# Four chained graph layers on one core: edges converted by GpSimd's DMA, small steps cut into pieces, new instruction orders

**Profiler page.** How to read it: one execution, slowest core, us unless ns; L and a number is a source line. 1 busy time by engine, 2 the same in 40 slices (tenths; PEclk the granted TensorE clock), 3 DMA queues, 4 the chain that set the end, 5 groups by cost and what they waited for, 6 DMA issues and landing times.

```text
span 1103.0 us, 16049 instructions
## 1 busy us (share of the span) xinstructions
PE 959.7 (87%) x5024; PEld 613.6 (56%) x5024; DVE 944.8 (86%) x2710; ACT 885.0 (80%) x1876; POOL 96.1 (9%) x138
## 2 busy tenths in 40 slices
PE   4677898989989898998989898998989799898875
PEld 3453655656565565656566565656556465655443
DVE  5396989899898989999898989989898998988543
ACT  3477897979889797979889797988979798887643
POOL 0101010010001010100101011010101100000000
PEclk8678999999999999999999999999999999999989
DMA  2101111020111102011111102011110201101000
GB/s 89 50 37 48 39 48 48 11 86 11 39 49 48 49 11 87 10 41 47 48 49 48 50 10 79 18 40 49 48 49 10 87 1 40 48 1 48 1 10 10
DMA packets 34028, 43.92 MB, mean 40 GB/s; under 512 B 1040, under 2 KB 17424, under 8 KB 33936
## 3 DMA queue, kind: packets, MB, share of 16 engines
q1 hardware_dynamic: 25488, 38.61, 11.1%
q10 hardware_dynamic: 8448, 4.20, 1.3%
HBM read 38.61 MB, written 4.19 MB: 39 GB/s over the span
## 4 chain that ended last, share of the span: by engine, by line
PE 47%; DVE 36%; ACT 7%; issue 6%; POOL 3%; DMA 0%; DVEq 0%; ACTq 0%; SPq 0%; POOLq 0%
DVE probs L611 9%; PE l_bank L879 6%; DVE probs L625 6%; PE x_bank L968 5%; PE a_bank L911 4%; DVE sess L781 3%; PE r_bank L1029 3%; DVE sess L774 3%; PE n_bank L1029 2%; PE n_bank L1044 2%; ACT hn L367 2%; PE n_bank L1047 2%; PE l_bank L934 2%; PE r_bank L1032 2%; PE h_bank L1032 2%
## 5 line engine op out<-in xcount | busy, mean ns | idle before, releaser
L625 DVE SCALAR_TENSOR_TENSOR probs<-spread,s_lift,probs 128x512 f32<-128x512 f32 x320 | 232.9, 746 | 1.8
L611 DVE CUSTOM_DVE_ANT_0 probs<-spread,mask 128x512 f32<-128x512 f32 x320 | 211.9, 684 | 3.4 <-ACT spread L427 3.1
L443 ACT ACTIVATE pT<-l_bank 128x512 f32<-128x512 f32 x256 | 153.7, 600 | 40.9 <-PE l_bank L879 40.9
L435 ACT ACTIVATE probs<-probs,shift_p 128x512 f32<-128x512 f32 x256 | 185.0, 723 | 1.0 <-DVE probs L625 1.0
L879 PEld LDWEIGHTS l_bank<-ident,probs 128*128 128x128 f32 x1024 | 123.8, 144 | 78.8 <-issue 40.5
L879 PE MATMUL l_bank<-ident,probs 128*128 128x128 f32 x1024 | 155.0, 277 | 10.0 <-ACT probs L435 9.1
L349 POOL TENSOR_TENSOR rstd<-var_eps,power 128x4 f32<-128x4 f32 x64 | 72.8, 1137 | 961.0 <-DVE var_eps L605 636.3
L367 ACT ACTIVATE hn<-x,shift,rstd 128x128 f32<-128x128 f32 x192 | 79.4, 498 | 34.6 <-POOL shift L351 34.6
L934 PE MATMUL l_bank<-hT,dst_rep 128*128 128x512 f32 x128 | 72.1, 646 | 12.9 <-ACT pT L443 11.0
L427 ACT ACTIVATE spread<-l_bank 128x512 f32<-128x512 f32 x64 | 38.4, 600 | 42.2 <-PE l_bank L934 42.2
L1015 PE MATMUL y_bank<-hn,sess 128*128 128x128 f32 x512 | 64.3, 279 | 8.3 <-DVE sess L781 8.3
(11 more groups left out here) (174 smaller groups left out, 2010.0 us busy)
## 6 DMA issues: line engine op xcount, KB each, us to landing
adj_i<-in_adj SPq DMA_DIRECT2D x16, 1024.0 KB, 5.1
adjt_i<-in_adj_t SPq DMA_DIRECT2D x16, 1024.0 KB, 5.5
xin<-in_x SPq DMA_DIRECT2D x16, 256.0 KB, 2.9
out<-out_sb ACTq DMA_DIRECT2D x16, 256.0 KB, 4.8
weights_sb<-in_weights SPq DMA_DIRECT2D x1, 840.0 KB, 4.6
```

Source lines behind the costliest of these rows:

```text
L435: s.activation(row, row, ACT.Exp, bias=shift_p[:, head, c:c + 1], accum_out=den[:, head, c:c + 1]).then_inc(probs_ready, 1)
L443: s.activation(pT[:, head - 1, :, c * P:(c + 1) * P], l_banks[unit % 2][:, :].rearrange("p (j i) -> p j i", j=C), ACT.Copy).then_inc(pT_co ...
L611: chain.link(v.tensor_tensor_reduce(out=row, in0=spread_row, in1=mask, scale=1.0 / LIFT, scalar=-3e38, op0=ALU.subtract, op1=ALU.max, accu ...
L625: v.scalar_tensor_tensor(row, spread_row, source, row, ALU.min, ALU.subtract, reverse1=True).then_inc(ready, 1)
```

**Timings so far.**

| what | before |
|---|---|
| median of 3 runs | 1114.03 us |
| the profiled execution | 1104.81 us |
| its span | 1103.0 us |
| TensorE busy | 959.7 us (87%) |
| VectorE busy | 944.8 us (86%) |
| ScalarE busy | 885.0 us (80%) |
| GpSimd busy | 96.1 us (9%) |
| mean granted clock of TensorE | 0.968 |

**Computes.**

```python
h = relu(layernorm(x)); x = x + L0(h, adj)   # attention, one head
h = relu(layernorm(x)); x = x + L1(h, adj)   # attention, four heads
h = relu(layernorm(x)); x = x + L2(h, adj)   # four edge kinds, sigmoid
h = relu(layernorm(x)); x = x + L3(h, adj)   # gated graph net, three rounds

# L0 (L1 the same for each head, with adj == 1):
e = leaky_relu(s1[:, :, None] + s2[:, None, :]); att = softmax(where(adj == 0, -inf, e)); out = att @ Wh
# L2: alpha = sigmoid(e_k where adj == k, for k = 1..4); out = alpha @ h + bias
# L3: A = (adj != 0); three times: aggr = A.T @ (h @ weight[i]); h = gru_cell(aggr, h)
```

**Patch.** The sign step on ScalarE is gone: a DMA issued by GpSimd reads the adjacency a second time from HBM and converts it to fp32r on the way. It waits in GpSimd's list for the last aggregation of the graph two before, and the steps of the norms stand in the same list. The load of the next adjacency no longer waits for the edges.

Each norm's statistics become three steps of VectorE (stats, aggr, mean), whose order against other steps is free, and its four normalized chunks four steps of ScalarE. The shift becomes three steps (top, below, max), which are placed between the first subtractions of the logits; these no longer wait for the shift, the exponential does. The products of layers 0 and 1 and the small steps around the denominators, x2 and the state are steps of their own too. All tables of orders are new.

```diff
-L_STEPS = (["stats1", "norm1", "count", "rows1", "mask1", "dst1", "edges", "values1"]
-           + [f"n{c}" for c in range(4)] + ["max1", "dst2"]
+L_STEPS = (["stats1", "aggr1", "mean1"] + [f"norm1_{c}" for c in range(4)] + ["count", "rows1", "mask1", "dst1", "edges", "values1"]
+           + [f"n{c}" for c in range(4)] + ["dst2"]
            + [step for n in range(16)
-              for step in [f"v{n}"] + [f"q{n - 1}"] * (n > 0) + [f"dst{n // 4 + 3}"] * (n in (2, 6))
-              + [f"n{n + 4}"] * (n < 12) + [f"max{n // 4 + 2}"] * (n in (3, 7, 11))] + ["q15"])
+              for step in [f"below{n // 4 + 1}"] * (n % 4 == 1) + [f"v{n}"] + [f"top{n // 4 + 1}"] * (n % 4 == 0)
+              + [f"max{n // 4 + 1}"] * (n % 4 == 1) + [f"q{n - 1}"] * (n > 0) + [f"dst{n // 4 + 3}"] * (n in (2, 6))
+              + [f"n{n + 4}"] * (n < 12)] + ["q15"])
...
 BEGIN = (
...
 WHEN = {
...
-                    sp.wait_ge(edges_ready, p.before().count(1, 1))
                 sp.dma_start(adj_i[:], rows(adj, p.graph)).then_inc(adj_loaded, 16)
...
             def step_of(p, step):
-                if step[:5] == "stats":
-                    deviation(p, int(step[5]))
+                if step == "edges":
+                    if p.before(2).exists():
+                        pool.wait_ge(agg_ready, p.before(2).count(LAYERS, LAYERS))
+                    g.dma_start(edges[:, p.graph % 2, :, :], rows(adj, p.graph)).then_inc(edges_loaded[p.graph % 2], 16)
+                if step[:4] == "mean":
+                    deviation(p, int(step[4]))
...
-            def norm(p, n, rows):
-                act.wait_ge(ln_ready[n], p.count(1, 1))
-                for c in range(C):
-                    last = s.activation(hn[n][:, c, :], rows[:, c, :], ACT.Relu, bias=shift[n][:, c:c + 1],
-                                        scale=rstd[n][:, c:c + 1])
-                last.then_inc(hn_ready[n], 1)
+            def norm(p, n, c, rows):
+                if c == 0:
+                    act.wait_ge(ln_ready[n], p.count(1, 1))
+                s.activation(hn[n][:, c, :], rows[:, c, :], ACT.Relu, bias=shift[n][:, c:c + 1],
+                             scale=rstd[n][:, c:c + 1]).then_inc(hn_ready[n], 1)
...
-                elif step == "edges":
-                    act.wait_ge(adj_loaded, p.count(16, 16))
-                    if p.before(2).exists():
-                        act.wait_ge(agg_ready, p.before(2).count(LAYERS, LAYERS))
-                    s.activation(edges[:, p.graph % 2, :, :], adj_i[:, :, :], ACT.Sign).then_inc(edges_ready, 1)
...
                 elif step[0] == "v" and step[1:].isdigit():
                     unit = int(step[1:])
                     head, c = unit // C + 1, unit % C
+                    if c == 0:
+                        act.wait_ge(shift_ready, p.count(H1, head))
                     act.wait_ge(logits_ready, p.count(UNITS, unit + 1))
...
-            def sums(p, n, rows, chain, scale=None):
+            def sums(n, rows, chain):
                 for c in range(C):
                     last = v.bn_stats(stats[n][:, c, :], rows[:, c, :])
-                chain.own(last)
+                chain.link(last)
+
+            def moments_of(n, chain):
+                chain.wait()
                 for c in range(C):
                     last = v.bn_aggr(moments[n][:, c, :], stats[n][:, c, :])
-                chain.own(last)
+                chain.link(last)
+
+            def deviation_of(n, chain):
+                chain.wait()
                 v.tensor_scalar(minus_mean[n][:, :], moments[n][:, :, 0], -1.0, None, ALU.mult)
...
-            def shifts(head, chain, ready):
+            def shift_part(p, head, part):
                 k = min(head, 1)
-                chain.wait()
-                chain.link(v.tensor_scalar(empty[k][:, :], rmax[:, head, :], -2.0, -MASK, ALU.mult, ALU.add))
-                chain.own(v.scalar_tensor_tensor(above[k][:, :], rmax[:, head, :], -1.0, s1_lift[:, head, :],
-                                                 ALU.mult, ALU.add))
-                chain.own(v.scalar_tensor_tensor(below[k][:, :], rmax[:, head, :], -SLOPE, empty[k][:, :], ALU.mult,
-                                                 ALU.max))
-                v.tensor_tensor(shift_p[:, head, :], above[k][:, :], below[k][:, :], ALU.min).then_inc(ready, 1)
+                heads, nth = (1, 1) if head == 0 else (H1, head)
+                if part == "top":
+                    dve.wait_ge(max_ready[k], p.count(heads, nth))
+                    v.scalar_tensor_tensor(above[k][:, :], rmax[:, head, :], -1.0, s1_lift[:, head, :], ALU.mult, ALU.add)
+                    v.tensor_scalar(empty[k][:, :], rmax[:, head, :], -2.0, -MASK, ALU.mult,
+                                    ALU.add).then_inc(shift_step[k], 1)
+                elif part == "below":
+                    dve.wait_ge(shift_step[k], p.count(2 * heads, 2 * nth - 1))
+                    v.scalar_tensor_tensor(below[k][:, :], rmax[:, head, :], -SLOPE, empty[k][:, :], ALU.mult,
+                                           ALU.max).then_inc(shift_step[k], 1)
+                else:
+                    dve.wait_ge(shift_step[k], p.count(2 * heads, 2 * nth))
+                    v.tensor_tensor(shift_p[:, head, :], above[k][:, :], below[k][:, :],
+                                    ALU.min).then_inc(shift_ready if head else shift0_ready, 1)
...
                 elif step == "mix":
                     dve.wait_ge(n_ready, p.count(LAYERS, n))
-                    cc.own(v.scalar_tensor_tensor(n_t[:, :], z_t[:, :], -1.0, n_t[:, :], ALU.add, ALU.mult))
+                    cc.link(v.scalar_tensor_tensor(n_t[:, :], z_t[:, :], -1.0, n_t[:, :], ALU.add, ALU.mult))
+                elif step == "state":
+                    cc.wait()
                     v.scalar_tensor_tensor(state[:, layer % 2, :], keep[:, :], 0.5, n_t[:, :], ALU.mult,
                                            ALU.subtract).then_inc(state_ready, 1)
```

More of the change, by code:

```diff
@@ L20 @@
 PLAIN = 1024.0
-A_STEPS = (["stats0", "norm0", "rows0", "mask0", "dst0", "src0", "values0"] + [f"m{c}" for c in range(4)] + ["max0"]
-           + ["u0", "u1", "t0", "u2", "t1", "u3", "t2", "t3", "sum0", "x1"])
-L_STEPS = (["stats1", "norm1", "count", "rows1", "mask1", "dst1", "edges", "values1"]
-           + [f"n{c}" for c in range(4)] + ["max1", "dst2"]
+A_STEPS = (["stats0", "aggr0", "mean0"] + [f"norm0_{c}" for c in range(4)] + ["rows0", "mask0", "dst0", "src0", "values0"] + [f"m{c}" for c in range(4)]
+           + ["u0", "top0", "u1", "t0", "below0", "u2", "t1", "max0", "u3", "t2", "t3", "den0", "rden0"] + [f"sum0_{c}" for c in range(4)] + ["x1"])
@@ L27 @@
+L_STEPS = (["stats1", "aggr1", "mean1"] + [f"norm1_{c}" for c in range(4)] + ["count", "rows1", "mask1", "dst1", "edges", "values1"]
+           + [f"n{c}" for c in range(4)] + ["dst2"]
            + [step for n in range(16)
-              for step in [f"v{n}"] + [f"q{n - 1}"] * (n > 0) + [f"dst{n // 4 + 3}"] * (n in (2, 6))
-              + [f"n{n + 4}"] * (n < 12) + [f"max{n // 4 + 2}"] * (n in (3, 7, 11))] + ["q15"])
-B_STEPS = (["sum", "x2", "stats2", "norm2", "rows2"] + [f"z{n}" for n in range(4)] + ["kinds"]
-           + [f"s{n}" for n in range(4)] + [f"w{n}" for n in range(4)] + ["x3", "stats3", "norm3", "rows3"])
@@ L32 @@
-GATES = (("split", "agg", "hidden_r", "hidden_n", "joint_r", "joint_n", "hidden_z", "joint_z", "mix", "turn"),
-         ("hidden_r", "agg", "hidden_n", "joint_r", "joint_n", "hidden_z", "joint_z", "mix", "turn"))
+              for step in [f"below{n // 4 + 1}"] * (n % 4 == 1) + [f"v{n}"] + [f"top{n // 4 + 1}"] * (n % 4 == 0)
+              + [f"max{n // 4 + 1}"] * (n % 4 == 1) + [f"q{n - 1}"] * (n > 0) + [f"dst{n // 4 + 3}"] * (n in (2, 6))
+              + [f"n{n + 4}"] * (n < 12)] + ["q15"])
@@ new lines @@
+B_STEPS = ([f"sum1_{j}" for j in range(4)] + ["den1", "scaled", "x2", "stats2", "aggr2", "mean2"]
+           + [f"norm2_{c}" for c in range(4)] + ["rows2"] + [f"z{n}" for n in range(4)] + ["kinds"]
+           + [f"s{n}" for n in range(4)] + [f"w{n}" for n in range(4)] + ["x3", "stats3", "aggr3", "mean3"]
+           + [f"norm3_{c}" for c in range(4)] + ["rows3"])
+GATES = (("split", "agg", "hidden_r", "hidden_n", "joint_r", "joint_n", "hidden_z", "joint_z", "mix", "state", "turn"),
+         ("hidden_r", "agg", "hidden_n", "joint_r", "joint_n", "hidden_z", "joint_z", "mix", "state", "turn"))
@@ L41 @@
 BEGIN = (
[L42 to L49, removed]
+    (210, 36600, 43889, 50589, 57239, 63948, 70640, 77287, 83959, 90649, 97352, 104043, 110749, 117465,
+     124183, 130846),
+    (29886, 37293, 43994, 50643, 57343, 64040, 70693, 77371, 84058, 90756, 97444, 104161, 110859, 117593,
+     124259, 130946),
+    (30810, 37527, 44198, 50896, 57582, 64228, 70907, 77580, 84306, 90977, 97717, 104385, 111132, 117800,
+     124474, 131235),
+    (31001, 37693, 44340, 51047, 57740, 64397, 71070, 77773, 84470, 91161, 97863, 104586, 111286, 117954,
+     124665, 131398),
```

(185 more changed lines are left out.)

**Effect.** The kernel now needs 3.4% less time.

The changed kernel takes 1074.73 us (median of 4 runs, 1074.52 to 1075.21) against 1112.67 us for the kernel before in the same runs: ratio 0.9664, 95% interval 0.9628 to 0.9701, about 38 us less. The profiled executions differ by less, 1103.0 to 1073.4 us of span, since the one of before was among its fastest: its runs near 1105 us have a mean granted clock of TensorE of 0.969 of full speed, those from 1112 us on mostly one of 0.959 to 0.962, while the four of the changed kernel have 0.972 to 0.974.

What follows compares the result with a forecast made beforehand. It took VectorE and TensorE as the two bounds of the steady part. From 1114 us it took off 13 us for waits behind ScalarE and 6 us for small steps, filling and draining: 1095 us, range 1062 to 1126 us.

Steps and rivals of the forecast that it cites:

- the main term: VectorE's waits behind ScalarE: an emptier ScalarE and finer steps should remove about a third of some 40 us, 13 us.
- What remains to be won is idle time.: In the steady part, 400 to 468 us, about 5.7 us of 68 idle on VectorE, and part of filling and draining.
- takes no work from VectorE or TensorE: The change leaves the work of VectorE and TensorE as it was and takes only the sign step, 30.4 us, from ScalarE.
- VectorE's waits for its own small steps vanish behind other work ... 6 us: These waits, together with pieces of products and norms letting critical steps go ahead in filling and draining, give 6 us.
- VectorE's waits for ScalarE, of which a third of 40 us should go, 13 us: Three waits, 21.5 us between 300 and 900 us, some 40 us over the span; about a third goes, 13 us.
- The way to the other side: GpSimd's new DMA holds up the norms, 2 us for each of 16 graphs: 1146 us; slower by over 1%: 0.20.
- The second read of the adjacency: 1 MB more for each graph from HBM, on DMA engines busy only 0.14 of the time.

**Why the prediction was wrong.**

It forecast 19 us less (1095 us) where the change brought 38 us (1074.7 against 1112.7 us, ratio 0.9664): the direction was right, the size was half, and the main term had the wrong cause.

**The main cause** is that VectorE no longer waits between the small dependent steps of each softmax's shift. With the shift alone put back in one piece, the changed kernel took 1106.9 us, 32.2 us more, at the same granted clock of TensorE (0.973 against 0.972); that is as much as 85% of the gain. There are 80 shifts of four steps on 128x4 elements. In one piece, a step that waits for the step just ahead starts 0.19 to 0.20 us after it, and where the two are independent, 0.07 us after it. Placed between the subtractions, all four are followed after 0.07 us in most places: start to start they take 26.1 us in all instead of 50.1, and 53.4 us with the shift put back. Those 27.3 us are most of the 31.3 us by which that run's span grew. VectorE's busy time fell from 944.8 to 915.3 us with the same 2710 instructions, and its idle time stayed at 158 us; with the shift put back it was busy 937.6 us, so that 22.3 us of the fall are the shift's and 7.2 us belong to the other new pieces and orders.

**"What remains to be won is idle time."** This step failed. The idle time of VectorE did not change in sum (158.2 and 158.1 us); what was won lies in its busy time. The sum hides two moves: with the shift in one piece and 1.9 us more of ScalarE for each graph, the new orders left VectorE idle for 175.2 us, 17 us more than before; without that load it was 167.1 us, and with the shift spread 158.1. The prediction took the busy time as fixed, since the change "takes no work from VectorE or TensorE", and so put no price on the waits between dependent steps beyond the idle time that they show. Their price lay mostly in the busy column, as overlap lost between one step and the next; only the starts in order of time show it.

**"VectorE's waits for its own small steps vanish behind other work ... 6 us"**, together with the pieces of norms and products. The mechanism was named, and its size was wrong by a factor of five: 32.2 us for the shift alone. Most of that could be estimated from the trace of before: three waits in each of 80 shifts, each 0.125 us dearer than no wait, are 80 * 3 * 0.125 = 30 us; start to start 24.0 us of it were saved.

The Trainium skill, page "VectorE: DVE Perf Modes", section "The DRAIN you can't avoid", says that the next operation does not start before the pipeline is empty, that one which is not held starts earlier, and that in a row of eight copies a semaphore between them costs nothing extra. The trace of this case agrees with the earlier start (0.07 us behind a step of 0.16 us). It disagrees on the semaphore for steps this small: 0.19 to 0.20 us from start to start with a wait for the step just ahead, 0.07 us without one. The measurement decides.

**VectorE's waits for ScalarE, of which a third of 40 us should go, 13 us.** The three waits that were counted did fall, from 21.5 us between 300 and 900 us to at most 10.2, but VectorE then waited elsewhere, 18.5 us for a transpose of TensorE and 12.2 us for a gate of ScalarE in the same stretch. ScalarE's relief is a real but smaller term that shows only in the new order. An unused copy of 1.9 us for each graph added to the changed kernel cost 14.7 us; with the shift in one piece the same copy cost 10.1 us (1106.9 to 1117.0). So the size of 13 us was near the mark, and so was the way: the copy raised VectorE's idle time from 158.1 to 166.9 us, and its longest wait, for a gate of ScalarE, grew by as much (37.3 to 46.1 us). What the forecast lacked here is that the new orders add idle time of their own. In the old order the edges by DMA brought 2.5 us alone.

**The sum that the runs give**, part by part: the changed kernel with both the shift in one piece and the copy on ScalarE, that is the new orders with the smaller pieces alone, took 1117.0 us, about 4 us over before (ratio 1.0046); without the copy 1106.9, 10.1 us less; with the shift spread 1074.7, 32.2 us less. Taken in the other order the shift is worth 27.6 us (1117.0 to 1089.4) and the copy 14.7. The copy stands in for the sign step, but at another place in ScalarE's list. The orders are needed all the same: spread around the first subtraction in the old order the shift brought 9.8 us, joined there with the edges by DMA nothing (1111.5 us), and in three pieces in the old order it cost 80 us, as the exponentials came too late. So the orders are no cause of their own; they let the two others count.

**The way to the other side**, GpSimd's new DMA holding up the norms, did not come about in the changed kernel: ScalarE's waits for GpSimd fell from 39.1 to 26.0 us. The second read of the adjacency found room, as forecast: the DMA engines' busy share in the stretch from 400 to 468 us rose from 0.14 to 0.23, and a load of the edges landed 5.7 us after its issue. The Trainium skill, page "DMA: Bandwidth & Descriptors", section "Anatomy of one DMA — SWDGE (gpsimd) path", gives a fixed 2.0 us and the bytes at 436 GB/s, an estimate of 4.4 us for 1 MiB; the trace has 5.7 us, for a load that also converts.

**Left open**: how the 4 us of loss divide between the orders and the pieces of norms and products, and why the edges by DMA took the gain of the shift away in the old order. There VectorE stayed as little busy as with the shift alone (936.1 and 935.4 us) but idled 174.8 us instead of 162.7, and ScalarE waited 42.6 us for GpSimd's part of the norms instead of 32.6. That looks like the way to the other side that the prediction feared, but no run tests it. TensorE's granted clock from 300 to 900 us was 0.98 there, 0.99 with the shift alone and 1.00 in the changed kernel; that is an observation, and no run took the clock apart from the rest. Open too is the difference between the 38 us of the medians and the 29.6 us of the two profiled executions: some 8 us go with a lower mean clock of TensorE in most executions of the kernel before (0.959 to 0.962), of which there is no trace.

**What to carry to other kernels.**

On a busy VectorE, count a chain of small dependent steps by the starts in the timeline, not by idle time or by durations: most of the price of each wait is hidden in the busy column (some 0.09 of 0.12 us here). Where such a chain repeats often, put independent large steps between its members, and let the consumer on the other engine wait for the result, not VectorE's own next step. Do it with an order that brings the chain's end in time; the same pieces in an order made for another cut cost 80 us here.

**What was not expected of the hardware.**

Two independent small VectorE steps overlap: 0.16 us long, 0.07 us apart. The 128x512 steps do it as well (0.75 us long, 0.66 us to the next start), and a wait for the step just ahead takes that overlap away. The kernel before has both cases: the second of these steps waits for the first and starts 0.72 us after it, the fourth doesn't wait for the third and starts 0.61 us after it.

```profile
147.69 0.69 DVE L804 SCALAR_TENSOR_TENSOR hid_n<-r_t,hid_n 128x512 f32<-128x512 f32 x1
148.41 0.69 DVE L807 TENSOR_TENSOR hid_n<-h_bank,hid_n 128x512 f32<-128x512 f32 x1
...
150.15 0.68 DVE L812 SCALAR_TENSOR_TENSOR keep<-z_t,state 128x512 f32<-128x512 f32 x1
150.76 0.68 DVE L815 SCALAR_TENSOR_TENSOR n_t<-z_t,n_t 128x512 f32<-128x512 f32 x1
```

A step that only reads a buffer sets when that buffer can be loaded again. With the edges back on ScalarE behind the last aggregation, the mask of the next graph waited 77.7 us in all for the adjacency, and the kernel took 1167.2 us; by DMA the edges need no part of that buffer.
